# Node targets loaded once with a halo, sources and weights on another queue, and the first group placed ahead of the weights

### What does this kernel compute?

```python
h = relu(layernorm(x))
a = relu(segment_sum((h @ W1)[src], dst, n) + b1)
x = x + segment_sum((a @ W2)[src], dst, n) + b2
h = relu(layernorm(x))
e = edge_attr @ W_e + b_e
m = concat([h[dst], h[src], e]) @ W_pre + b_pre
# mean, min, max and std of m over the edges of each target, each plain,
# times log(deg + 1) / avg_log and times avg_log / log(deg + 1)
out = x + (concat([h, agg, agg * amp, agg * att]) @ W_post + b_post) @ W_lin + b_lin
```

### What does the change do?

The targets go into one tile `halo` of 514 columns, loaded once with rows that overlap by two elements; previous, own and next target are three views of it. The two source loads go out on ScalarE's queue, ahead of the weights there, which no longer wait for the edges. VectorE's weight block becomes a function that is called before group 1 instead of before group 0, and the four small stores of ScalarE that depend on it move behind group 0 too. Counts of the start semaphores are shifted accordingly. (The longest part, the weight block moved into `weights()`, is cut.)

```diff
@@ -171,7 +171,9 @@
         R = GROUPS
         big = [sb(f"big{n}", [P, GROUP]) for n in range(12)]
         cnt, whole, deg, logd, rlogd, keep, same_next = (t[0:R, :] for t in big[0:7])
-        dsti, nexti, previ, srci = (t[0:R, :].bitcast(I32) for t in big[8:12])
+        halo = sb("halo", [R, GROUP + 2], I32)
+        previ, dsti, nexti = (halo[:, n:n + GROUP] for n in range(3))
+        srci = big[11][0:R, :].bitcast(I32)
         masks_b = sb("masks_b", [R, 2, GROUP], BF16)
         ones = sb("ones", [P, COLS])
         sidx_all = sb("sidx_all", [R, GROUP], I32)
@@ -383,15 +385,11 @@
         loads = []
         full = (R - 1) * GROUP
         flat = lambda v: v.rearrange("(r c) -> r c", c=GROUP)
-        loads += [(dsti[0:R - 1, :], flat(dst[0:full])),
-                  (dsti[R - 1:R, 0:E - full], row(dst[full:E])),
-                  (nexti[0:R - 1, :], flat(dst[1:full + 1])),
-                  (nexti[R - 1:R, 0:E - full - 1], row(dst[full + 1:E])),
-                  (previ[0:1, 1:GROUP], row(dst[0:GROUP - 1])),
-                  (previ[1:R - 1, :], flat(dst[GROUP - 1:full - 1])),
-                  (previ[R - 1:R, 0:E - full + 1], row(dst[full - 1:E])),
-                  (srci[0:R - 1, :], flat(src[0:full])),
-                  (srci[R - 1:R, 0:E - full], row(src[full:E]))]
+
+        overlapping = bass.AP(tensor=dst.tensor, offset=dst.offset + GROUP - 1, ap=[[GROUP, R - 2], [1, GROUP + 2]])
+        loads += [(halo[1:R - 1, :], overlapping), (halo[0:1, 1:GROUP + 2], row(dst[0:GROUP + 1])),
+                  (halo[R - 1:R, 0:E - full + 1], row(dst[full - 1:E]))]
+        src_loads = [(srci[0:R - 1, :], flat(src[0:full])), (srci[R - 1:R, 0:E - full], row(src[full:E]))]
         twice = lambda v: v.rearrange("f (o c) -> f o c", o=1).to_broadcast([D, 2, D])
@@ -419,7 +417,7 @@
                 for n, v in enumerate((src, dst)):
                     sp.dma_start(first_idx[:, n, :, :], v[0:SLOTS * GROUP].rearrange(
                         "(g p k) -> p g k", p=P, k=TILES)).then_inc(s_first, 16)
-                sp.wait_ge(s_init, 4)
+                sp.wait_ge(s_init, 2)
                 for d, v in loads:
                     sp.dma_start(d, v).then_inc(s_ld, 16)
                 for d, v in wloads[:SYNC_WEIGHTS]:
@@ -722,7 +720,7 @@
             T(ps[0:1, 4, 0:R], whole[:, GROUP - 1:GROUP], ident[0:R, 0:R]).then_inc(s_pe, 1)
             pe.wait_ge(s_dv, 4)
             T(ps[0:R, 5, 0:1], carry[0:1, 0:R], ident[0:1, 0:1]).then_inc(s_pe, 1)
-            pe.wait_ge(s_dv, 5)
+            pe.wait_ge(s_dv, 6)
             pe.wait_ge(s_wrow, 32)
 
             def dense_product(b, i, s):
@@ -892,20 +890,24 @@
         def _(act):
             A = nc.scalar.activation
             with nc.allow_non_contiguous_dma(reason="columns of a bias"):
-                act.wait_ge(s_ld, 16 * len(loads))
+                act.wait_ge(s_init, 3)
+                for d, v in src_loads:
+                    act.dma_start(d, v).then_inc(s_ld, 16)
                 for d, v in wloads[SYNC_WEIGHTS:]:
                     act.dma_start(d, v).then_inc(s_wld, 16)
-            act.wait_ge(s_init, 4)
+            act.wait_ge(s_init, 5)
             act.wait_ge(s_iota, 3)
             A(logb[:, :], bins[:, :], ACT.Ln).then_inc(s_ac, 1)
             A(two_col[:, 0:1], one_col[:, :], ACT.Ln, bias=one_col[:, :]).then_inc(s_ac, 1)
             A(two_col[:, 1:2], one_col[:, :], ACT.Sqrt, bias=eps_col[:, :], scale=0.0).then_inc(s_ac, 1)
-            act.wait_ge(s_dv, 2)
-            act.dma_start(hop1[DEFAULT:DEFAULT + 1, :], b1relu[:, :]).then_inc(s_def, 16)
-            act.dma_start(hop2[DEFAULT:DEFAULT + 1, :], b2all[0:1, :]).then_inc(s_def, 16)
-            act.wait_ge(s_dv, 5)
-            act.dma_start(f_h[D:D + 1, :], browc[:, :]).then_inc(s_wrow, 16)
-            act.dma_start(w_dense[D:D + 1, :], crow[:, :]).then_inc(s_wrow, 16)
+
+            def weight_rows():
+                act.wait_ge(s_dv, 2)
+                act.dma_start(hop1[DEFAULT:DEFAULT + 1, :], b1relu[:, :]).then_inc(s_def, 16)
+                act.dma_start(hop2[DEFAULT:DEFAULT + 1, :], b2all[0:1, :]).then_inc(s_def, 16)
+                act.wait_ge(s_dv, 5)
+                act.dma_start(f_h[D:D + 1, :], browc[:, :]).then_inc(s_wrow, 16)
+                act.dma_start(w_dense[D:D + 1, :], crow[:, :]).then_inc(s_wrow, 16)
 
             flat3 = lambda t: t.rearrange("p k f -> p (k f)")
@@ -943,6 +945,8 @@
                 def step(i, s):
                     g = SLOTS * i + s
                     lo = 0 if layer == 1 else TILES
+                    if layer == 1 and isinstance(i, int) and g == 1:
+                        weight_rows()
                     sums_of_squares(b, lo, g, lambda: evacuate(*before(i, s)) if before(i, s) else None)
                     if before(i, s, RESULT + 1):
                         stores(*before(i, s, RESULT + 1))
@@ -1024,13 +1028,13 @@
         @block.vector
         def _(dve):
             V = nc.vector
-            V.memset(dsti[:, :], FAR).then_inc(s_init, 1)
-            V.memset(nexti[:, :], FAR).then_inc(s_init, 1)
-            V.memset(previ[:, :], -1).then_inc(s_init, 1)
-            V.memset(one_col[:, :], 1.0)
-            V.memset(eps_col[:, :], EPS)
+            V.memset(halo[:, :], FAR).then_inc(s_init, 1)
+            dve.wait_ge(s_init, 1)
+            V.memset(halo[0:1, 0:1], -1).then_inc(s_init, 1)
             V.memset(srci[:, :], 0).then_inc(s_init, 1)
             V.memset(ones[:, :], 1.0).then_inc(s_init, 1)
+            V.memset(one_col[:, :], 1.0)
+            V.memset(eps_col[:, :], EPS).then_inc(s_init, 1)
             V.memset(sign[0:D, :], 1.0)
             V.memset(sign[D:P, :], -1.0)
             V.memset(weT[:, 0:D], 0.0)
@@ -1045,7 +1049,7 @@
             chain.begin(0)
             link = chain.link
             link(V.memset(carry[:, :], 0.0))
-            dve.wait_ge(s_ld, 16 * len(loads))
+            dve.wait_ge(s_ld, 16 * (len(loads) + len(src_loads)))
 
             link(V.tensor_tensor(keep[:, :], dsti[:, :], previ[:, :], ALU.is_equal))
             link(V.tensor_tensor(same_next[:, :], dsti[:, :], nexti[:, :], ALU.is_equal))
@@ -1067,59 +1071,63 @@
             V.tensor_copy(rec_f[:, :, 4], part_i[:, :]).then_inc(s_recready, 1)
 
             dve.wait_ge(s_wld, 16 * len(wloads))
-            dve.wait_ge(s_pe, 1)
-            V.tensor_copy(weT[:, D:P], ps[0:D, 0, 0:D])
...
-            dve.wait_ge(s_pe, 5)
-            link(V.tensor_copy(carry_col[:, :], ps[0:R, 5, 0:1]))
+            dve.wait_ge(s_iota, 3)
+
+            def weights():
+                dve.wait_ge(s_pe, 1)
+                V.tensor_copy(weT[:, D:P], ps[0:D, 0, 0:D])
...
+                dve.wait_ge(s_pe, 5)
+                V.tensor_copy(carry_col[:, :], ps[0:R, 5, 0:1]).then_inc(s_dv, 1)
+                dve.wait_ge(s_dv, 6)
 
             def degrees(n):
@@ -1236,6 +1244,8 @@
 
                 def grow(i, s):
                     g = SLOTS * i + s
+                    if layer == 1 and isinstance(i, int) and g == 1:
+                        weights()
                     o.begin(g)
                     if not before(i, s):
                         biased(b, i, s)
```

More of the change, by code:

```diff
@@ L587, in _ @@
             pool.wait_ge(s_ident0, 1)
-            pool.wait_ge(s_init, 5)
+            pool.wait_ge(s_init, 4)
             pool.affine_select(out=ident[:, :], in_=ident[:, :], compare_op=ALU.not_equal, fill=1.0, base=0,
@@ L1118, in _ @@
-            V.tensor_copy(w_dense[0:D, :], ps[0:D, 1, 0:D])
-            V.tensor_tensor(browc[:, :], ps[0:1, 6, 0:3 * D], brow[:, :, :].rearrange("o a f -> o (a f)"), ALU.add)
-            V.tensor_tensor(crow[:, :], ps[0:1, 2, 0:D], brow[:, 0, :], ALU.add).then_inc(s_dv, 1)
-            dve.wait_ge(s_pe, 5)
-            link(V.tensor_copy(carry_col[:, :], ps[0:R, 5, 0:1]))
+            dve.wait_ge(s_iota, 3)
+            def weights():
+                dve.wait_ge(s_pe, 1)
+                V.tensor_copy(weT[:, D:P], ps[0:D, 0, 0:D])
+                V.tensor_copy(wpdT[:, :], ps[0:D, 0, D:2 * D])
+                V.tensor_copy(wpxT[:, :], ps[0:D, 0, 2 * D:3 * D])
+                V.tensor_copy(wpsT[:, 0:3, :].rearrange("p a f -> p (a f)"), ps[0:D, 1, 0:3 * P])
+                V.tensor_copy(wpsT[:, 3:6, :].rearrange("p a f -> p (a f)"), ps[0:D, 2, 0:3 * P])
+                link(V.tensor_tensor(wsum[:, :, :], wsh[:, :, MEAN, :], wsh[:, :, MIN, :], ALU.add))
+                V.tensor_tensor(wsum[:, :, :], wsum[:, :, :], wsh[:, :, MAX, :], ALU.add).then_inc(s_dv, 1)
+                dve.wait_ge(s_ac, 3)
+                link(V.tensor_copy(hist[:, :], hist_i[:, :]))
+                link(V.tensor_tensor(hl[:, :], hist[:, :], logb[:, :], ALU.mult))
+                link(V.tensor_reduce(avg[:, 0:1], hl[:, :], AX, ALU.add))
+                link(V.tensor_reduce(avg[:, 1:2], hist[:, :], AX, ALU.add))
+                link(V.reciprocal(avg[:, 2:3], avg[:, 1:2]))
```

(36 more changed lines are left out.)

### What does the profiler show before the change?

One profiled execution on the slowest core, in us unless ns is written; L12 is line 12 of the kernel. 1 busy time (PEld: TensorE's weight loads), 2 busy tenths in 40 slices (PEclk: granted clock), 3 DMA queues, 4 the chain that ended last, 5 costly groups with the idle time before them and its releaser, 6 DMA issues.

```text
span 2638.1 us, 57962 instructions
## 1 busy us (share of the span) xinstructions
PE 2314.9 (88%) x13782; PEld 2009.4 (76%) x13782; DVE 2027.4 (77%) x5199; ACT 1017.0 (39%) x4124; POOL 1936.1 (73%) x1970
## 2 busy tenths in 40 slices
PE   2999999999997898999899986988889888888896
PEld 1777767777776898888898984877778777777776
DVE  5887778777777887878787766877777777778774
ACT  1443434333341322222222223554445454454452
POOL 4777777777775777777777755777777777777775
PEclk9666666666668899988889877999999999999998
DMA  2434433434444565555665655444444444444441
GB/s 78 108 109 113 109 110 111 111 109 112 110 107 81 109 118 117 113 112 116 114 116 111 112 112 114 108 97 101 99 97 105 96 97 102 98 97 105 95 98 27
DMA packets 402890, 274.25 MB, mean 104 GB/s; under 512 B 195178, under 2 KB 350975, under 8 KB 402748
## 3 DMA queue, kind: packets, MB, share of 16 engines
q1 hardware_dynamic: 338296, 211.75, 28.9%
q0 software_dynamic: 62720, 61.61, 17.2%
q10 hardware_dynamic: 1830, 0.38, 0.1%
HBM read 184.08 MB, written 92.13 MB: 105 GB/s over the span
## 4 chain that ended last, share of the span: by engine, by line
POOL 37%; issue 29%; DMA 12%; DVE 8%; PE 8%; SPq 4%; ACT 1%; POOLq 1%; ACTq 0%; DVEq 0%
POOL x L601 25%; POOL out_dram L605 7%; PE ps L689 6%; DMA rec<-rec_d 5%; DMA x<-hop,slots 5%; POOL xd L601 5%; DVE ps L1223 2%; DVE hot L1208 1%; ACT sq L916 1%; DMA big<-in_src_dram 1%; SPq L477 1%; SPq L478 1%; SPq L469 1%; DVE st L1151 1%; SPq L468 1%
## 5 line engine op out<-in xcount | busy, mean ns | idle before, releaser
L601 POOL DMA_INDIRECT x<-hop,slots x784 | 756.4, 965 | 290.0 <-issue 224.6
L916 ACT ACTIVATE sq<-xc 128x64 f32<-128x64 f32 x1176 | 284.2, 243 | 997.0 <-DVE xc L1153 970.7
L605 POOL DMA_INDIRECT out_dram<-z,sidx x392 | 400.9, 1023 | 132.7 <-issue 119.5
L601 POOL DMA_INDIRECT x<-in_x_dram,rec x376 | 383.0, 1019 | 144.3 <-issue 117.0
L601 POOL DMA_INDIRECT xd<-in_x_dram,rec x376 | 362.3, 963 | 114.6 <-issue 108.2
L689 PEld LDWEIGHTS ps<-w,S 65*128 65x128 f32 x1568 | 382.0, 327 | 66.0 <-issue 53.0
L689 PE MATMUL ps<-w,S 65*128 65x64 f32 x1568 | 397.7, 411 | 27.7 <-ACT z L940 26.0
L689 PE MATMUL ps<-table_hi,hot 128*128 128x196 f16 x1568 | 325.8, 274 | 72.6 <-DVE slots L1227 68.4
L689 PE MATMUL ps<-table_lo,hot 128*128 128x196 f16 x1568 | 324.5, 273 | 0.0
L689 PE MATMUL ps<-hot_hi,hot_lo 128*128 128x392 f16 x784 | 261.8, 468 | 24.3 <-DVE hot_hi L1198 21.1
L1151 DVE TENSOR_REDUCE st<-x 128x8 f32<-128x512 f32 (+1 forms) x294 | 175.2, 596 | 130.7 <-DMA x<-in_x_dram,rec 127.3
(11 more groups left out here) (209 smaller groups left out, 4602.6 us busy)
## 6 DMA issues: line engine op xcount, KB each, us to landing
hop<-z SPq DMA_DIRECT2D x196, 128.0 KB, 1.9
x<-xboth_d SPq DMA_DIRECT2D x98, 256.0 KB
masks<-masks_d SPq DMA_DIRECT2D x98, 256.0 KB
x<-in_x_dram SPq DMA_DIRECT2D x195, 128.0 KB, 2.1
out_dram<-o SPq DMA_DIRECT2D x195, 128.0 KB
kp<-masks_d SPq DMA_DIRECT2D x196, 64.0 KB, 2.5
xboth_d<-x SPq DMA_DIRECT2D x98, 128.0 KB
xboth_d<-xd SPq DMA_DIRECT2D x196, 64.0 KB
```

The costliest lines, as they stand in the source:

```text
L601: pool.indirect_dma_start(dest, None, table, bass.IndirectOffsetOnAxis(ap=index.bitcast(U32), axis=0)).then_inc(done, 16)
L605: pool.indirect_dma_start(table, bass.IndirectOffsetOnAxis(ap=index.bitcast(U32), axis=0), source, None, bounds_check=N - 1, oob_is_err=Fa ...
L916: ins = A(b["sq"][:, k, :], b["xc"][:, k, :], ACT.Square, accum_out=b["st"][:, 1, k:k + 1])
```

### What were the times without the change?

| what | value |
|---|---|
| time, median of 3 runs | 2640.55 us (2639.37 to 2643.4) |
| profiled execution | 2639.87 us, span 2638.1 us |
| PE, DVE, POOL, ACT busy | 88%, 77%, 73%, 39% of the span |
| chain that ended last | POOL 37%, issue 29%, DMA 12%, DVE 8%, PE 8% |
| of the chain, the load of `src` (`big<-in_src_dram`) | 1% |

### What happened to the run time?

The kernel needs nearly the same time, 0.28% less.

The changed kernel takes 2633.68 us (median of 10 runs, 2627.26 to 2636.41), the kernel before, measured beside it, 2640.03: a ratio of 0.9972, 95% interval 0.9961 to 0.9983. That is 7 us less, between 4.5 and 10. The profiled execution took 2635.03 us (span 2633.3) after 2639.87 (span 2638.1). The shares on the page hardly differ (PE 88%, DVE 77%, POOL 74%, ACT 39% of the span), and the start is where to look.

The account below looks back on a forecast made before the run. The prediction took the start to be bound by waits for transfers, with nothing saturated. Earlier loads, less what the moved weights give back, start group 1 9.8 us earlier: 2640.5 less 9.8 is about 2630.5 us, between 2621 and 2639.

Parts of the forecast that it names:

- The start is a line of waits for transfers, and GpSimd, which has no slack after its last pause, carries an earlier start to the end.: Kernel start: engines wait in line for transfers; GpSimd, without slack from 82.87 us, passes 9.8 us to the first stage's end.
- Part of what the loads win is given back, because VectorE idles for group 0's mask row, which is loaded from the stored records, and the weights run only after group 0.: VectorE before group 1: weights no longer fill the mask row wait, so part of 18 us won on loads is lost.
- Group 1 starts at 52.7, 9.8 us earlier.: VectorE: loads at 13.5, group 0 from 32.5 to 37.6, weights 15.05 us, so group 1 near 52.7 instead of 62.5.
- Nothing further is lost behind group 1.: From group 1 to the first stage's end: the whole 9.8 us should arrive, with later stages untouched.
- The big transfers cost about 7 us each, so half of them cost half.: Early loads: four transfers at about 7 us each; the two left land after 7 to 14 us, likeliest at 13.5.
- The rival, that the loads stay late and the kernel gets slower, at 2645 us.: Start: loads share a limit with gathers, land near 28, group 1 starts 4.7 us later: 2645 us; slower given 0.06.

### Why was the prediction right, and what was mis-sized?

The main cause of the outcome is that the early loads of the edges land sooner: VectorE's first comparison, which waits for all of them, moved from 31.50 to 15.58 us. What is left of these 15.9 us at GpSimd's last pause in the first stage is 5.2 us, which accounts for the 7 us (4.5 to 10) that the kernel gained. They land sooner because two of the three loads of 97 rows are gone: with nothing but those three loads cut into 96 rows and 1, the kernel before took 2615.23 us beside 2638.43. About twice the gain was given away again, because the same change put the 15 us weight block (VectorE's products and copies of weights) behind group 0: with the weights put back ahead of it and the new loads kept, the kernel took 21 us less than before instead of 7, and with the old loads and the weights behind group 0 it took 10.6 us more.

- *The start is a line of waits for transfers, and GpSimd, which has no slack after its last pause, carries an earlier start to the end.* Right. Over six changed kernels the time follows the end of that pause ("weights behind" or "ahead" means of group 0):

| kernel | first comparison, us | group 1, us | last pause ends, us | ratio to before | us less than before |
|---|---|---|---|---|---|
| before | 31.50 | 62.50 | 82.87 | 1 | |
| old loads, weights behind | 31.78 | 70.36 | 92.31 | 1.0040 (1.0027 to 1.0054) | -10.6 |
| the whole change, but sources on SyncE's queue | 18.06 | 58.24 | 81.03 | 0.9987 (0.9976 to 0.9998) | 3.4 |
| the whole change (new loads, weights behind) | 15.58 | 56.27 | 77.68 | 0.9972 (0.9961 to 0.9983) | 7.4 |
| the whole change, source load cut to 96 + 1 rows | 8.16 | 48.09 | 69.59 | 0.9951 (0.9937 to 0.9965) | 13.0 |
| new loads, weights ahead | 14.80 | 42.79 | 61.98 | 0.9920 (0.9902 to 0.9938) | 21.2 |
| before, three loads of 97 rows cut to 96 + 1 | 9.49 | 40.66 | 59.93 | 0.9902 (0.9874 to 0.9930) | 25.9 |

 The last column is 1 less the ratio, times the time of before on that chip (2640.03, 2646.06 or 2638.43 us); the pause came earlier by -9.4, 1.8, 5.2, 13.3, 20.9 and 22.9 us, nearly one to one. Pauses are read from one profiled execution each: for the whole change the second stage's first gather is only 2.4 us earlier (829.00 after 831.40), so the carrying is well shown for the large shifts and only roughly for the small ones.
- *Part of what the loads win is given back, because VectorE idles for group 0's mask row, which is loaded from the stored records, and the weights run only after group 0.* Right: it idled 12.3 us, and of the 21.2 us by which group 0 started earlier 6.2 were left at group 1. The forecast did not price the other order: with the new loads and the weights put back ahead, group 1 started at 42.79 and not 56.27, so the new order cost 13.5 us there, more than the 6.2 that were left.
- *Group 1 starts at 52.7, 9.8 us earlier.* The term that was mis-sized: it started at 56.27, 6.2 us earlier. The loads landed at 15.6 and not 13.5 (2.1 us), the stretch from the first comparison to the mask row's issue took 17.2 and not 16.0 us (1.2), for the wait for the record stores grew from 4.8 to 5.8, and the mask row took 3.4 and not 2.5 us to arrive (0.9). The forecast's own terms put group 0 at 32.0 us (13.5, 16.0 and 2.5) where it wrote 32.5, which hid 0.5 of these 4.2 us. Group 0 and the weight block kept their lengths, 5.1 and 14.9 us.
- *Nothing further is lost behind group 1.* A miss of 1 us: group 1 started 6.2 us earlier, the last pause ended 5.2 earlier. The one-hot rows of group 1 waited 1.9 us for TensorE, which could count group 0 only behind the weight products and the two small weight rows that follow them (issued at 56.21 and 56.86; TensorE went on at 58.70).
- *The big transfers cost about 7 us each, so half of them cost half.* The time came near by luck, for the wrong reason. It is not a price for each transfer or byte: with the three loads of 97 rows cut into 96 rows and 1, the kernel before had all its 781 KB by 9.49 us. The change helped because it took two of the three 97-row transfers away (the overlapping target load has 96 rows, the two single rows apart); the one that stayed, the source load, held VectorE until 15.58, and cut in the same way it held nobody: the first comparison came at 8.16, right behind VectorE's own fills.
- *The rival, that the loads stay late and the kernel gets slower, at 2645 us.* The loads did not stay late. Where they do, with the old loads and the weights behind group 0, the kernel does get slower by what that order costs: 2657.83 us beside 2646.06.

What the 97-row transfers do inside can be read from the share of the core's 16 DMA engines that SyncE's queue kept busy, of which one engine makes 6.25%. In the kernel before this share was 6.5% from 4 to 10 us, with 64 packets of 2 KB, one for each row, and 6.2% from 18 to 21.5 us: one engine's worth at a time. At 64 rows in 6 us, 97 rows take an estimated 9.1 us and three such loads 27 us, nearly all of the 28 us from the first issue at 3.16 to 31.50. With the three loads cut, the same queue was 67.3% busy from 4 to 8 us and moved 0.78 MB in that time. The rows do not say which engine it was. The Trainium skill's page DMA: Bandwidth & Descriptors, section Why a DMA increments its semaphore by 16 and not by 1, says that a transfer is spread over the largest number of engines, up to 16, that divides its outermost size, so 97 rows would go through one engine and 96 through 16. The traces agree, in those shares and in the two runs with cut loads, which lost their wait: 8.16 and 9.49 us for the first comparison after 15.58 and 31.50.

### What carries over to other kernels?

When several loads end one wait, find out which of them lands last and why before cutting bytes: here the row count of 97, not the number of transfers, cost 22 us of waiting, and cutting one row off each of three loads gained more than the whole change (26 us against 7). Moving a block out of the way of the first piece of work helps only if that piece is ready to run in its place; a block that fills a wait for free should stay in it. In a stage whose slowest engine has no slack, an earlier end of its last pause reaches the end of the kernel nearly one to one, so that pause is what to measure, not the first piece of work.

### What was not expected of the hardware?

A slow transfer also holds up its issue. In the kernel before, SyncE took 10.69 us to issue seven target loads and 7.87 us for two source loads:

```profile
13.88 7.87 SPq L424 DMA_DIRECT2D big<-in_src_dram  x2
```

With the 97-row ones cut, nine took 2.93 us and three 0.93, though there were more of them. In the changed kernel, on ScalarE's queue the two source loads took 3.16 us, and three with the 97-row one cut 1.24:

```profile
2.19 1.24 ACTq L896 DMA_DIRECT2D big<-in_src_dram  x3
```

This is the timeline of the changed kernel with its source load cut. So the weights behind those loads were issued late as well: SyncE's first weight went out at 21.80 us before, and at 7.10 with the three loads cut. Why the issue is held up, and how far ahead of a slow transfer a queue can run, no run here shows.
